# Skewed reads of the relative bias: issued by SyncE instead of GpSimd

## The diff under test

The function `read` is moved from GpSimd's program to SyncE's, where it is called in each turn ahead of `write`. In turn n SyncE issues the reads of pair n+4 and then the writes of pair n+5. GpSimd keeps only the spreading of the values.

```diff
                 @block.sync
                 def _(sp):
+                    def read(p):
+                        for h in range(2):
+                            slot = (2 * p + h) % ROUND
+                            sp.wait_ge(s_wr[slot], 16 * (2 * p // ROUND + 1))
+                            sp.sem_inc(s_seen_sp, 1)
+                            if p >= len(bias):
+                                sp.wait_ge(s_soft, piece(p - len(bias), NU - 1, h) + 1)
+                            skewed = bass.AP(rel[slot].ap().tensor, P - 1, [[REL_W - 1, P], [1, REL_W]])
+                            sp.dma_start(bias[p % len(bias)][:, h, :], skewed).then_inc(s_rd[slot], 16)
+
                     def write(p):
                         sp.wait_ge(s_eev, NU * (p + 1))
...
                     for n in range(-REL, NP - SOFT):
+                        if (p := pair_at(n, READ)) is not None:
+                            read(p)
                         if (p := pair_at(n, REL)) is not None:
                             write(p)
...
                 @block.gpsimd
                 def _(pool):
-                    def read(p):
-                        for h in range(2):
-                            slot = (2 * p + h) % ROUND
-                            pool.wait_ge(s_wr[slot], 16 * (2 * p // ROUND + 1))
-                            pool.sem_inc(s_seen_sp, 1)
-                            if p >= len(bias):
-                                pool.wait_ge(s_soft, piece(p - len(bias), NU - 1, h) + 1)
-                            skewed = bass.AP(rel[slot].ap().tensor, P - 1, [[REL_W - 1, P], [1, REL_W]])
-                            pool.dma_start(bias[p % len(bias)][:, h, :], skewed).then_inc(s_rd[slot], 16)
-
                     pool.wait_ge(vals.s_zero, 3)
-                    for n in range(-READ, NP):
-                        if n >= 0 and n % 2 == 0:
-                            vals.spread_values(pool, n // 2, n // 2 % 2)
-                        if (p := pair_at(n, READ)) is not None:
-                            read(p)
+                    for g in range(NBH // GROUP):
+                        vals.spread_values(pool, g, g % 2)
```

## The program it belongs to

```python
q = (jnp.einsum('bsd,ed->bse', query, Wq) + bq).reshape(B, S, H, dh).transpose(0, 2, 1, 3)
...
QEr = jnp.einsum('bhsd,ld->bhsl', q, Er_s)
Srel = _skew(QEr)
QK = jnp.einsum('bhsd,bhtd->bhst', q, k)
attn = (QK + Srel) / math.sqrt(dh)
attn = jnp.where(causal[None, None], attn, -jnp.inf)
attn = jax.nn.softmax(attn, axis=-1)
out = jnp.einsum('bhst,bhtd->bhsd', attn, v)
```

## Baseline

| | before |
|---|---|
| time, median of 3 runs | 1203.28 us (1201.51 to 1209.36) |
| time of the profiled execution | 1203.28 us |
| its span | 1201.5 us |
| TensorE matmuls busy | 1048.1 us (87%) |
| VectorE busy | 663.7 us (55%) |
| ScalarE busy | 636.6 us (53%) |
| GpSimd busy | 236.0 us (20%) |
| hardware queue q1 | 146.51 MB, 35.7% of 16 engines |
| software queue q0 | 52.18 MB, 12.7% of 16 engines |

### Profiler output for the unedited kernel

How to read it: one execution, slowest core, us unless ns; L and a number is a source line. 1 busy time by engine, 2 the same in 40 slices (tenths; PEclk the granted TensorE clock), 3 DMA queues, 4 the chain that set the end, 5 groups by cost and what they waited for, 6 DMA issues and landing times. The chain is left out here.

```text
span 1201.5 us, 21977 instructions
## 1 busy us (share of the span) xinstructions
PE 1048.1 (87%) x6945; PEld 657.0 (55%) x6979; DVE 663.7 (55%) x1993; ACT 636.6 (53%) x1275; POOL 236.0 (20%) x530
## 2 busy tenths in 40 slices
PE   7989999999978698999999982558999999987487
PEld 5545565555545498999999971212333333325254
DVE  4427888888956611211111105758666666765697
ACT  2456877877633232333333322526777777753697
POOL 0011111111100122322222210012222222330222
PEclk9958999999999899999999995869999999998799
DMA  5097898989849337666667634542111111100001
GB/s 184 1 341 265 318 326 301 330 321 320 302 141 359 138 112 248 217 229 219 214 222 231 219 118 148 180 148 67 47 46 47 46 46 46 46 20 10 0 32 40
DMA packets 75342, 199.55 MB, mean 166 GB/s; under 512 B 7880, under 2 KB 40904, under 8 KB 69256
## 3 DMA queue, kind: packets, MB, share of 16 engines
q1 hardware_dynamic: 62312, 146.51, 35.7%
q0 software_dynamic: 12960, 52.18, 12.7%
HBM read 134.82 MB, written 63.83 MB: 165 GB/s over the span
## 5 line engine op out<-in xcount | busy, mean ns | idle before, releaser
L785 DVE CUSTOM_DVE_ANT_0 unused<-mpsS,mask_bias 128x512 bf16<-128x512 f32 x256 | 172.0, 691 | 83.3 <-PE mpsS L718 82.9
L1527 ACT ACTIVATE hT<-ph,w 128x128 f32<-128x128 f32 x312 | 89.2, 369 | 204.6 <-PE ph L1501 204.6
L812 ACT ACTIVATE mPT<-mpsB 128x512 f32<-128x512 f32 x256 | 152.6, 597 | 84.2 <-PE mpsB L725 69.1
L1501 PE MATMUL ph<-xT,w 128*128 128x128 f32 x1248 | 150.3, 280 | 6.6 <-DMA w<-in_w1p 6.4
L1546 DVE TENSOR_TENSOR xn<-py,b 128x256 f32<-128x256 f32 x39 | 16.6, 425 | 244.4 <-PE py L1511 244.4
L1501 PEld LDWEIGHTS ph<-xT,w 128*128 128x128 f32 x1248 | 146.0, 196 | 9.2 <-issue 9.0
L1511 PE MATMUL py<-w,hT 128*128 x624 | 141.2, 379 | 0.7 <-DVE xn L1546 0.7
L660 ACT ACTIVATE scores<-scores,nm 128x512 f32<-128x512 f32 (+3 forms) x256 | 125.6, 557 | 9.8 <-DVE nm L612 9.8
L1511 PEld LDWEIGHTS py<-w,hT 128*128 128x128 f32 x624 | 115.6, 190 | 15.2 <-issue 1.1
L718 PE MATMUL mpsS<-mqk 96*128 96x512 bf16 x256 | 101.0, 396 | 19.5 <-DMA mqk<-packed 15.4
L599 DVE CUSTOM_DVE_ANT_0 scores<-psS,bias 128x512 f32<-128x512 f32 (+3 forms) x176 | 77.9, 488 | 50.2 <-PE psS L540 46.8
(11 more groups left out here) (269 smaller groups left out, 1698.5 us busy)
## 6 DMA issues: line engine op xcount, KB each, us to landing
w<-in_w1p SPq DMA_DIRECT2D x39, 1028.0 KB, 5.6
rel<-stage SPq DMA_DIRECT2D x44, 640.0 KB, 6.7
bias<-rel POOLq DMA_DIRECT2D x44, 640.0 KB, 6.9
x<-rel POOLq DMA_DIRECT2D x20, 640.0 KB, 6.8
mqk<-packed SPq DMA_DIRECT2D x64, 192.0 KB
w<-in_w2p SPq DMA_DIRECT2D x8, 1024.0 KB, 12.8
rel<-x SPq DMA_DIRECT2D x10, 640.0 KB, 6.2
rel<-mask_bias SPq DMA_DIRECT2D x10, 640.0 KB, 7.8
```

Of the source, the lines that this page charges most:

```text
L785: nc.vector.tensor_tensor_reduce(out=unused[:, i, :], in0=psS[i % 2][:, :], in1=mask_bias[:, i, :], scale=1.0, scalar=-3.0e38, op0=ALU.add ...
L812: nc.scalar.activation(PT[r][:, j, :], psB[j % 2][:, :], ACT.Exp, scale=1.0 / 4).then_inc(s_exp, 1)
L1501: mm = nc.tensor.matmul(ph[half][:, q * P:(q + 1) * P], w1[i][:, dk * F + f * P:dk * F + (f + 1) * P], xT[i][:, dk, :], start=(dk == 0), s ...
L1527: g = nc.scalar.activation(hT[i][:, f, :], ph[half][:, q * P:(q + 1) * P], ACT.Gelu, bias=w1[i][:, DK * F + f:DK * F + f + 1])
```

## Forecast, written ahead of the run

TensorE was taken to set the pace at 8.1 us a pair, DMA close behind; with a turn near 7.7 us and at most 0.9 us plus a few to win, the sum was about 0: 1203 us, range 1195 to 1218 us.

## Timing with the edit

Change in run time: +3.4%.

The changed kernel takes 1246.73 us (median of 4 runs, 1243.53 to 1252.52) against 1206.32 us before in the same comparison (1201.51 to 1209.50). The ratio is 1.0343, with a 95% interval of 1.0285 to 1.0404: slower, by about 41 us (40.4 us between the medians, 3.43% by the ratio). The profiled executions differ by 46.5 us, 1248.0 against 1201.5.

The account below looks back on a forecast made before the run.

Parts of the forecast that it names:

- What the change saves: GpSimd, off the path, gains nothing by losing 0.53 us per issue; at most VectorE's 0.9 us wait and a few us at the ramp.
- Where a loss could come from: In SyncE's program, a pair's write may not issue before both writes of the pair ahead landed and its reads are out.
- The length of a turn: SyncE's new loop: four transfers, together 7.3 us, most latency hidden, so a turn near 7.7 us, below TensorE's 8.1 us.
- a full rate of 357 GB/s: DMA rate from 332/0.93 in the stretch from 210 us; at it each 0.655 MB transfer takes 1.84 us.
- the bad case: All of a write's 1.7 us latency shows in SyncE's loop, so a turn takes 9.0 us.
- One queue helps the reads and hurts the writes: On SyncE's queue, reads no longer compete with the next writes and should land sooner than the up to 10.8 us in two queues.
- The strongest way to slower: Turns of 9.0 instead of 8.1 us over some 28 pairs, 25 us less about 7, give 1221 us; slower by over 1% 0.20.
- 7 us of lead: Slack that the buffers give, taken off the 25 us loss over some 28 pairs.
- a lone write: A write taking 3.57 us from issue to its reader's release, from which a latency of 1.7 us was taken.
- the 10.8 us: In two queues, the longest time the last write of a pair took to release its reader.
- the rivals: Follow-up theories of the loss: SyncE's program order, the shared queue, place in that queue, or the hardware queue; no chances given.

## Review

### Why the prediction was wrong

The main cause of the 41 us, stated outright: in the changed kernel one engine's program holds the writes of a pair until the writes of the pair ahead have landed, and then puts the reads of that pair into the queue in front of the held writes. Each turn of this loop thus holds two reads and two writes one behind the other, and the landing of the writes is waited for with at most the next read behind them in the queue. It takes 9.98 us where the computing engines needed a pair every 8.24 us. The number that shows it: with the same hold and the same single queue, but the writes put in ahead of the reads, the kernel took 1203.62 us against 1206.25 us before (ratio 0.9975), where the changed kernel has a ratio of 1.0343.

Point by point:

- **What the change saves.** I gave GpSimd's relief no worth and put the most that could be won at a few us. That held: with the reads moved to ScalarE's queue, so that GpSimd was as free as in the changed kernel, the time was the same as before (ratio 1.0000).
- **Where a loss could come from.** The prediction named the right loop: SyncE may not issue a write before the writes of the pair ahead have landed and its reads are out. The trace after shows SyncE waiting 157.1 of 190 us for landings and 0.2 us for staging; before, it waited 166.7 us for staging.
- **The length of a turn.** This step failed. I took the four transfers of a turn at a full rate of 357 GB/s, 7.3 us together, hid most of the latency behind them, and came to a turn of 7.7 us, with 9.0 us as the bad case. It was 9.98 us, above even that. The view by stretch from 130 to 320 us (the last two numbers are DMA share and GB/s) splits the miss, first for the changed kernel, then for the one with the same hold and queue but the writes put in first:

```profile
130.00:320.00 190.00, 175.93 (x1504) 103.61 (x1502) 131.54 (x400) 125.08 (x238) 6.48 (x9) 0.95 0.82 260
```

```profile
130.00:320.00 190.00, 185.00 (x1807) 111.66 (x1806) 157.81 (x487) 150.88 (x291) 7.96 (x11) 1.00 0.88 321
```

  An estimate from them: of 9.98 us the DMA engines were busy for 0.82, 8.2 us, where I had 7.3, and idle for 1.8 us, where I let 0.4 us of latency show. With the writes first it was 7.2 us busy and 1.0 us idle of 8.21, and part of that idle time went to waiting for staging. So both terms were too small. The rate of 357 GB/s was taken where transfers of two queues overlapped; four transfers of 655 KB in 9.98 us are 263 GB/s. One turn after shows where the time goes. The writes were issued at 244.88 us, the reads ahead of them at 242.95 and 244.46:

```profile
243.00:244.50 1.50, 1.50 (x12) 1.38 (x11) 1.47 (x8) 1.24 (x3) 0.00 (x0) 0.61 0.62 116
244.50:246.50 2.00, 2.00 (x21) 1.19 (x19) 1.78 (x5) 0.00 (x0) 0.43 (x1) 0.50 1.05 305
246.50:248.00 1.50, 1.42 (x17) 0.75 (x12) 0.78 (x4) 0.96 (x4) 0.29 (x1) 0.91 0.68 106
248.00:249.00 1.00, 1.00 (x8) 0.43 (x6) 0.81 (x4) 0.86 (x3) 0.00 (x0) 1.00 0.77 251
249.00:252.50 3.50, 3.50 (x33) 1.95 (x33) 1.92 (x5) 2.42 (x4) 0.00 (x0) 1.00 0.95 396
```

  The first 6.0 us move 1.5 x 116 + 2.0 x 305 + 1.5 x 106 + 1.0 x 251, 1,194 KB, at 199 GB/s, about the bytes of two transfers; then 396 GB/s flow. By the order of issue the slow part is that of the two reads, with the last packets of the second write at its start, and the fast part that of the writes. The reads were not slow throughout: there are two stretches of 1.5 us at 116 and 106 GB/s and one of 2.0 us at 305 between them. With the writes first a turn has a slow stretch too, but a shorter one (184 and 246 GB/s from 205.0 to 206.0 us, and at least 287 in the rest from 202.5 to 209.5 us). Why the slow stretches are longer with the reads ahead was not tried by itself.
- **One queue helps the reads and hurts the writes.** I wrote that in one queue the reads no longer compete with the next writes and should land sooner. They did, in the median 7.2 us before and 5.4 us after. But the writes lost, 7.3 us to 8.5 us, and the loop hangs on the writes. I weighed only the half that helped.
- **The strongest way to slower.** I priced this loop at 0.9 us too much for each of 28 pairs, less 7 us of lead from the buffers, 1221 us, and gave slower a chance of 0.20. The form was right; the turn was too short by 1.0 us even there, and by 2.3 us in the forecast. With the measured turns, (9.98 - 8.24) x 28 - 7, the same sum gives 42 us, close to the 41 measured, but part of that is luck: the turns are those of the profiled executions, which differ by 46.5 us, and there the 49 us of the 28 pairs came through almost whole, so that of the 7 us of lead only some 2 show.
- **Two readings of rows, without weight for the miss.** I took 3.57 us as the time of a lone write from issue to the release of its reader, and 1.7 us of it as latency. It was not a lone write: the second write was issued within the same 0.81 us, and the time ends with GpSimd's issue. With SyncE issuing the read, the changed kernel had it out 3.02 us after the same write. And the 10.8 us from the last write of a pair to its reader were counted from the first write, at 223.45 us; from the last one, at 223.82, it is 10.4 us.

What the runs showed of the rivals. Holding the writes for the landings, with the reads in a queue of their own, cost 3 us (ratio 1.0025): SyncE then waited 143.0 us for landings as well, but the write was not behind the reads and landed in 6.8 us, so that a turn of 8.28 us just fitted. Reads and writes in one queue, with the next writes issued before the landings are waited for, cost nothing (ratio 1.0007), and one queue with the hold but the writes put in first cost nothing either (ratio 0.9975). The 41 us came only with all three: the hold, the one queue, and the reads ahead of the held writes. No run has the reads ahead without the hold, since in one program the wait of a read also holds what follows it. The kind of queue doesn't explain it: with the reads on a hardware queue of their own the time was that of before (ratio 1.0000), and with reads and writes in the same order in GpSimd's software queue the kernel lost as well, and more (1271.60 us).

The granted clock fell along with it, from 0.95 (70 to 345 us before) to 0.89 (70 to 391 us after) on the average, between its levels of 1.2 and 2.4 GHz. That can't have set the pace, since a slower TensorE would have shown as SyncE waiting for staging, and that was 0.2 us. In the turn shown TensorE sat idle 0.51 us up to 242.11, and the clock stood at the lower level (0.50) from 244.50 to 246.50 us. How the clock acts on what remains was not tried by itself.

The Trainium skill, page "DMA: Bandwidth & Descriptors", section "Issuing engines are not separate DMA queues", says that DMAs started by different engines run on the same 16 DMA engines and interleave, so that spreading the issue saves only the sequencer's time. As to bandwidth this case agrees: one queue with the writes first moved 321 GB/s from 130 to 320 us, two queues before 323 GB/s. As to time it does not follow here: an issue took the sequencer 0.32 to 0.53 us in the median, little beside the 1.7 us that each turn lost, and joining the queues with the reads ahead of the held writes cost 41 us. The same page's section "Queues, rings and completion order" bears on a place in the queue: an engine takes the descriptors of one ring in ring order, and goes round between rings of different queues. The landing of the writes agrees with it, by what stood ahead: in the median 4.6 us with the reads put in behind them, 6.8 to 7.8 us in the three traces with the reads in another queue, 8.5 us with the reads ahead.

### What to carry to other kernels

Before DMAs are moved from one engine to another, draw the loop that the new program order closes (issue, landing, next issue) and size it by landings measured with what stands ahead in the same queue, not by bytes over the full rate; if the loop comes near the pace of the computing engines, it will set the pace. Where a program must put several transfers into one queue, put in first those whose landing the next turn waits for, and last those that have slack: here that order alone was worth the whole 41 us. A second queue gave nearly the same protection here: with the same hold and the reads in GpSimd's queue 3 us were lost.

### What the runs showed of the hardware

- In the turn shown of the changed kernel, the 6.0 us that by the order of issue belong to the two reads moved 199 GB/s, the 3.5 us of the writes behind them 396 GB/s. The DMA share was 1.05 at 305 GB/s (in short stretches the view can show more than 1) and 0.95 at 396: a high DMA share does not say that bytes move at the full rate.
- Reads and writes in one queue reached the rate of two queues (321 against 323 GB/s) at nearly the same DMA share (0.88 against 0.90), when the writes were put in ahead of the reads. With the reads ahead it was 264 GB/s from 130 to 350 us.
- With the same order of reads and writes in one program, the software queue was slower than the hardware queue by 25 us (1271.60 against 1246.73 us), 10.40 against 9.98 us a pair.
